# Two half slabs per call instead of one in the running sums of |W|, in an attention and ternary FFN layer on eight cores

## The chip, the cores and the metric

One Trainium2 chip, all eight cores. Each core runs the same program on its own data; two cores share one of the four batch elements and take alternate blocks of 128 query rows. The cores exchange nothing. The metric is device time in microseconds of the slowest core.

## The reference, cut to what matters

```python
def ternary_quant(w):
    scale = jnp.mean(jnp.abs(w)) + EPS            # one number per matrix
    q = jnp.clip(jnp.round(w / scale), -1.0, 1.0) * scale
    return w + jax.lax.stop_gradient(q - w)

# attention: T = D = 2048, 16 heads of 128, mask multiplied onto the scores
scores = jnp.einsum('bthd,bshd->bhts', q, k) * tril
attn = softmax(scores / T ** 0.5)
x = x + layernorm(einsum('bhts,bshd->bthd', attn, v) @ Wo)
# FFN: W_up, W_gate, W_down of 8192 x 2048, ternary
hidden = silu(h @ wu.T) * (h @ wg.T)
x = x + layernorm(hidden @ wd.T)
```

The scale of each of the three FFN matrices is the mean of |W| over the whole matrix, 64 MB each in float32. So the FFN can't begin to quantize before every element of its matrices has been read once for the sum, and then each is read again for the product.

## The kernel before

The program runs in stages, and each engine has its own instruction list in the order in which the code emits its sections (`sec`, replayed at L1617, so that all rows have that line). Waits are on semaphores by buffer; an engine that waits holds everything behind it.

1. Layer norm of x and transposes, then the Q projection (16 column blocks).
2. Eight groups (`emit_group`, L796) of two heads. A group has a K stage (two projections of 2048 rows), a V stage (16 steps `st` of 128 rows, each 16 matmuls of 256 columns and one cast by DVE), and then two heads (`emit_head`, L874). The Wv columns of the next group are loaded by 16 DMAs on POOL's queue (`load_wvg`, L782) when the V stage has ended, so beside the first head; Wk goes out after the K stage.
3. A head runs over 16 chunks of 128 keys, with 1024 query columns at the first two chunks and 128 at the last two. For each chunk: scores on PE (`emit_S`, two chunks ahead), a mask multiply on DVE over 128 columns, Exp on ACT, then two products on PE that add up the denominator and the output. A head ends with a DVE add on the denominator (`den_f`), ACT's Ln and Exp on it, and a DVE cast.
4. 16 divisions of the heads by their denominators, loaded back through SP's queue.
5. The rest of the |W| sums, the scales, the Wo projection, the second layer norm, the FFN, the last layer norm.

The |W| sums are spread over stages 1 to 3 by `emit_abs` (L647). It takes work from two lists. `W_down` is 64 slabs for ACT: one DMA of 128x2048 float32 (1 MB) and one Abs with an accumulator. `W_up` and `W_gate` are 128 slabs for DVE, each in two halves: half 0 issues the 1 MB DMA on SP's queue and reduces the first 1024 columns, half 1 reduces the others and adds the two sums. All slabs go in turn into two buffers, `xtA` and `xtB` (L273). A load waits until the reduces of the slab before it in that buffer are done.

`emit_abs(2)` after each Q block (L780) and each K projection (L801) takes all 64 ACT slabs. `emit_abs(1, which="dve")` takes one half slab of DVE's list: after every fourth step of a V stage (L839) and after every second chunk of a head (L962), there after the chunk's mask and Exp and before its last two products. `emit_abs(len(abs_sched))` (L1098) takes what is left, after stage 4. Then `absP` is summed on DVE, over partitions by a small matmul, and the scales are made.

Of the kernel before, what the change touches and what calls it, by code (L numbers as in the profile page):

```python
# [170 lines left out]
def build_program(p: Par, debug=False):  # L171
# [215 lines left out]
    def next_qreg():  # L387
        r = qkv8[qkv_rr[0] % 8]
        qkv_rr[0] += 1
        return r  # L390
# [39 lines left out]
    with nc.Block() as blk:  # L430

        def sec(engname):
            def runner(fn):
                fn(recs[engname], W[engname])
            return runner
# [282 lines left out]
        def load_w_halves(dram, nb, pair, deps=()):  # L718
            dma_in("gpsimd", pair[0], pair[0].ap[:, :], dram[nb][:, 0:p.D // 2], deps)
            dma_in("gpsimd", pair[1], pair[1].ap[:, :], dram[nb][:, p.D // 2:p.D], deps)  # L720
# [45 lines left out]
        def kpair(ki):  # L766
            return wpairs[(p.DC + ki) % 2]
# [14 lines left out]
        def load_wvg(gi):  # L782
            h0 = gi * p.NG
            qwv = qof(wvg, "i")

            @sec("gpsimd")
            def _(g, w):
                wvg.wr(w)
                tk = None
                for dc in range(p.DC):  # L790
                    tk = qwv.inc(g.dma_start(
                        out=wvg.ap[:, dc * gw:(dc + 1) * gw],
                        in_=WvR[dc][:, h0 * 128:h0 * 128 + gw]))
                wvg.note_write(tk)

        def emit_group(gi):  # L796
            h0 = gi * p.NG
            for hh in range(p.NG):
                emit_proj_mms(h0 + hh, Kg, hh * p.T, h_T, p.T,
                              kpair(gi * p.NG + hh))  # L800
                emit_abs(2)  # L801
            for hh2 in range(p.NG):
                ki2 = (gi + 1) * p.NG + hh2
                if ki2 < nK:
                    load_w_halves(WkL, ki2, kpair(ki2))

            if gi == 0:
                load_wvg(0)

            for st in range(p.TT):  # L810
                reg = next_qreg()

                @sec("tensor")
                def _(t, w, st=st, reg=reg):
                    wvg.rd(w)
                    h_T.rd(w)
                    reg.wr(w)
                    hT = h_T.ap.rearrange("p (c t) -> p c t", c=p.DC)
                    ins = None
                    for dc in range(p.DC):  # L820
                        ins = t.matmul(reg.ap[:, 0:gw],
                                       hT[:, dc, st * 128:(st + 1) * 128],
                                       wvg.ap[:, dc * gw:(dc + 1) * gw],
                                       start=(dc == 0), stop=(dc == p.DC - 1))
                    tk = eP.inc(ins)
                    reg.note_write(tk)
                    wvg.note_read(tk)
                    h_T.note_read(tk)

                @sec("vector")  # L830
                def _(v, w, st=st, reg=reg):
                    reg.rd(w)
                    Vg.wr(w)
                    tk = eV.inc(v.tensor_copy(Vg.ap[:, st * gw:(st + 1) * gw],
                                              reg.ap[:, 0:gw]))
                    reg.note_read(tk)
                    Vg.note_write(tk)
                if st % 4 == 3:
                    emit_abs(1, which="dve")  # L839

            @sec("tensor")
            def _(t, w):
                U_b.rd(w)
                Vg.rd(w)
                psDen.wr(w)
                ins = None
                for c in range(p.TT):
                    ins = t.matmul(psDen.ap[0:p.TT, 0:gw],
                                   U_b.ap[:, c * p.TT:(c + 1) * p.TT],
                                   Vg.ap[:, c * gw:(c + 1) * gw],  # L850
                                   start=(c == 0), stop=(c == p.TT - 1),
                                   skip_group_check=True)
                tk = eP.inc(ins)
                psDen.note_write(tk)
                U_b.note_read(tk)
                Vg.note_read(tk)

            @sec("vector")
            def _(v, w):
                psDen.rd(w)  # L860
                vsufT.wr(w)
                tk = eV.inc(v.tensor_copy(vsufT.ap[:, :], psDen.ap[0:p.TT, 0:gw]))
                psDen.note_read(tk)
                vsufT.note_write(tk)

            if gi + 1 < p.NGRP:
                load_wvg(gi + 1)

            for hh in range(p.NG):
                emit_head(gi, hh)  # L870
# [3 lines left out]
        def emit_head(gi, hh):  # L874
# [56 lines left out]
            for ci, c in enumerate(chunks):  # L931
                cols, sbufs, s_ap, tbufs, t_ap = alloc[ci]

                @sec("vector")
                def _(v, w, c=c, cols=cols, sbufs=sbufs, s_ap=s_ap):
                    for b in sbufs:
                        b.rd(w)
                    masks_b.rd(w)
                    tk = eV.inc(v.tensor_tensor(s_ap[:, cols - 128:cols],
                                                s_ap[:, cols - 128:cols],  # L940
                                                masks_b.ap[:, c * 128:(c + 1) * 128],
                                                ALU.mult))
                    sbufs[-1].note_write(tk)
                    masks_b.note_read(tk)

                @sec("scalar")
                def _(s, w, cols=cols, sbufs=sbufs, s_ap=s_ap, tbufs=tbufs,
                      t_ap=t_ap):
                    for b in sbufs:
                        b.rd(w)  # L950
                    for b in tbufs:
                        b.wr(w)
                    tk = eA.inc(s.activation(t_ap, s_ap[:, 0:cols], AF.Exp))
                    for b in sbufs:
                        b.note_read(tk)
                    for b in tbufs:
                        b.note_write(tk)

                if ci + 2 < len(chunks):
                    emit_S(ci + 2)  # L960
                if ci % 2 == 0:
                    emit_abs(1, which="dve")  # L962

                @sec("tensor")
                def _(t, w, ci=ci, c=c, cols=cols, tbufs=tbufs, t_ap=t_ap):
                    for b in tbufs:
                        b.rd(w)
                    ones128.rd(w)
                    Vg.rd(w)
                    if ci == 0:  # L970
                        psDen.wr(w)
                        psOH.wr(w)
                    first = (ci == 0)
                    ins = None
                    for qb in range((cols + 511) // 512):
                        wdt = min(512, cols - qb * 512)
                        ins = t.matmul(psDen.ap[:, qb * 512:qb * 512 + wdt],
                                       ones128.ap[:, :],
                                       t_ap[:, qb * 512:qb * 512 + wdt],
                                       start=first, stop=False,  # L980
                                       skip_group_check=True)
                    tden = eP.inc(ins)
                    for qb in range((cols + 511) // 512):
                        wdt = min(512, cols - qb * 512)
                        ins = t.matmul(
                            psOH.ap[:, qb * 512:qb * 512 + wdt],
                            Vg.ap[:, c * gw + hh * 128:c * gw + (hh + 1) * 128],
                            t_ap[:, qb * 512:qb * 512 + wdt],
                            start=first, stop=False, skip_group_check=True)
                    tpv = eP.inc(ins)  # L990
                    psDen.note_write(tden)
                    psOH.note_write(tpv)
                    for b in tbufs:
                        b.note_read(tpv)
                    ones128.note_read(tden)
                    Vg.note_read(tpv)
# [57 lines left out]
        for gi in range(p.NGRP):  # L1054
            emit_group(gi)
# [612 lines left out]
```

How the kernel before makes its waits and increments, by code:

```python
    def inc(self, instr):  # L108
        instr.then_inc(self.sem, self.step)
        self.cnt += self.step
        return Tok(self.sem, self.cnt)
# [7 lines left out]
    def wait(self, *toks):  # L119
        for t in toks:
            if t is None:
                continue
            k = t.sem.num
            if self.hw.get(k, 0) < t.val:
                self.eng.wait_ge(t.sem, t.val)
                self.hw[k] = t.val
# [283 lines left out]
        def then_inc(self, sem, step):  # L410
            self.incs.append((sem, step))
            return self
# [4 lines left out]
        def wait_ge(self, sem, val):  # L417
            self.calls.append(("w", sem, val))
# [1185 lines left out]
        @sec("sync")  # L1604
        def _(sy, w):
            for ctr in dma_ctrs.values():
                if ctr.cnt:
                    sy.wait_ge(ctr.sem, ctr.cnt)
# [2 lines left out]
            def cb(eng):  # L1611
                for e in rec.calls:
                    if e[0] == "w":
                        eng.wait_ge(e[1], e[2])
                    else:
                        _, m, a, k, incs = e
                        ins = getattr(eng, m)(*a, **k)
                        for sem, step in incs:
                            ins.then_inc(sem, step)
```

## Time and profile before

| | us |
|---|---|
| median of the two runs shown (3523.75 and 3603.57) | 3563.66 |
| the profiled execution, its own time | 3363.0 |
| its span, core 4, the slowest | 3361.5 |
| span of the fastest core (core 0) | 3328.6 |

In that execution the engines of core 4 were busy: PE 2511.4 us (75% of the span), DVE 1467.1 (44%), ACT 1103.2 (33%), POOL 314.4 (9%). The mean granted clock of TensorE was 0.870 of 2.4 GHz; over the cores it was 0.863 to 0.888. DMA moved 498 MB at a mean of 148 GB/s. By the windows of the trace the stages lie so: layer norm and Q up to 393 us, the eight groups to 1260, the divisions to 1317, the rest of the sums and the scales to 1508, Wo and the second layer norm to about 1880, then the FFN.

How to read it: shares of busy time are averages over stages with different limits, so a change in one stage is read from that stage's rows. A row of the timeline gives the start and the length of an instruction, and in brackets how long its engine had been idle before it and what ended that.

### The profile page before, as it was taken

To read this page: it belongs to the slowest core of one execution; us is meant where nothing else is said; L and a number is where in the kernel's file an instruction comes from. 1 tells how busy PE (TensorE), PEld (TensorE's weight loads), DVE (VectorE), ACT (ScalarE), POOL (GpSimd) and SP (SyncE) were. 2 spreads that over 40 slices of the span, in tenths; PEclk is the share of its full clock that TensorE was granted. 3 is DMA by queue.
4 is the path that set the end of the run, shared out by engine and by line. 5 is a ranking of instruction groups with operands and counts; after the bars stand their busy time and mean duration, and the time that the engine had idled before them with its cause. 6 is when DMAs were issued, how large, how long until landed. Compare 5 with 4: busy or idle time off the path is not lost.

```text
span 3361.5 us, 37146 instructions; the slowest of 8 cores (3328.6 to 3361.5 us)
## 1 busy us (share of the span) xinstructions
PE 2511.4 (75%) x11940; PEld 1244.1 (37%) x12132; DVE 1467.1 (44%) x2124; ACT 1103.2 (33%) x1221; POOL 314.4 (9%) x593
## 2 busy tenths in 40 slices
PE   3567778988898886006632899999999999999990
PEld 2432345534554452002212344444444444444440
DVE  4521144445444554660143545444454545353535
ACT  3443222233223320000024634435352525261612
POOL 1001111011110100001110101001010101010100
PEclk8568989888998895559975999999999999999995
DMA  4469855465555623762333735445363626271714
GB/s 128 141 201 238 203 132 154 138 184 154 144 146 163 188 101 107 271 237 41 41 91 125 232 126 156 146 126 176 100 194 91 191 82 212 65 216 61 211 51 163
DMA packets 136957, 498.20 MB, mean 148 GB/s; under 512 B 15728, under 2 KB 40304, under 8 KB 112192
## 3 DMA queue, kind: packets, MB, share of 16 engines
q1 hardware_dynamic: 54176, 297.89, 26.3%
q0 software_dynamic: 82592, 197.93, 23.4%
q8 instruction: 103, 1.69, 0.2%
q14 instruction: 86, 0.70, 0.1%
HBM read 512.46 MB, written 16.84 MB: 157 GB/s over the span
## 4 chain that ended last, share of the span: by engine, by line
PE 44%; DMA 18%; DVE 17%; issue 10%; ACT 9%; DVEq 0%; POOL 0%; ACTq 0%; POOLq 0%; SPq 0%
PE R L1617 44%; DVE arena_d L1617 5%; DMA arena_x<-GateL 4%; DVE arena_b L1617 4%; ACT qmC L1617 4%; DVE absP L1617 3%; DMA wqkD<-WqL 3%; DVE stripB L1617 2%; ACT stripA L1617 2%; ACT arena_d L1617 2%; DMA hbufB<-WoR 2%; DMA arena_x<-xs 2%; DVE stats L1617 2%; DMA arena_x<-UpL 2%; DMA arena_x<-xq 1%
## 5 line engine op out<-in xcount | busy, mean ns | idle before, releaser
L1617 PE MATMUL R<-arena_c,arena_d 128*128 128x512 bf16 x4382 | 1005.7, 379 | 113.2 <-DVE arena_d L1617 36.3
L1617 PEld LDWEIGHTS R<-arena_c,arena_d 128*128 128x128 bf16 x4480 | 432.4, 99 | 674.4 <-issue 190.0
L1617 PE MATMUL R<-arena_b,arena_d 128*128 128x512 bf16 x2007 | 446.2, 382 | 19.0 <-DVE arena_d L1617 16.9
L1617 DVE TENSOR_REDUCE absP<-arena_x 128x1 f32<-128x1024 f32 x256 | 306.1, 1211 | 97.1 <-DMA arena_x<-GateL 53.6
L1617 ACT ACTIVATE arena_d<-arena_x,s_up 128x1024 bf16<-128x1024 f32 x128 | 146.3, 1143 | 609.0 <-DVE arena_d L1617 597.8
L1617 PEld LDWEIGHTS R<-arena_b,arena_d 128*128 128x128 bf16 x2048 | 201.0, 98 | 264.2 <-issue 27.5
L1617 DVE CAST arena_d<-R 128x256 bf16<-128x256 f32 (+1 forms) x192 | 98.6, 513 | 343.2 <-PE R L1617 343.2
L1617 ACT ACTIVATE stripA<-R 128x256 bf16<-128x256 f32 (+5 forms) x128 | 86.3, 674 | 473.0 <-PE R L1617 353.7
L1617 PE MATMUL R<-arena_d,arena_a 128*128 128x256 bf16 x2048 | 227.4, 274 | 12.6 <-DMA arena_d<-WvR 12.6
L1617 DVE TENSOR_TENSOR down_acc<-down_acc,R 128x2048 f32<-128x2048 f32 x56 | 128.1, 2287 | 233.0 <-PE R L1617 233.0
L1617 DVE TENSOR_TENSOR arena_d<-arena_d,qmC 128x1024 bf16<-128x1024 bf16 x128 | 88.6, 692 | 314.3 <-ACT qmC L1617 314.3
L1617 PEld LDWEIGHTS R<-arena_d,arena_a 128*128 128x128 bf16 x2048 | 201.5, 98 | 39.1 <-issue 13.1
L1617 PE MATMUL R<-ident_b,arena_x 128*128 128x128 f32 x352 | 85.0, 422 | 160.3 <-ACT arena_x L1617 105.0
L1617 ACT ACTIVATE arena_x<-arena_x 128x2048 f32<-128x2048 f32 x64 | 122.0, 1906 | 151.3 <-DMA arena_x<-DownR 151.3
L1617 ACT ACTIVATE arena_d<-arena_x,s_gate 128x1024 bf16<-128x1024 f32 x128 | 146.0, 1141 | 57.2 <-DVE arena_d L1617 57.2
L1617 ACT ACTIVATE rstdA<-mvA,epsb 128x1 f32<-128x1 f32 x14 | 4.1, 291 | 487.6 <-DVE mvA L1617 487.6
L1617 PE MATMUL R<-absP,onescol 128*1 128x6 f32 x2 | 0.2, 170 | 189.6 <-DVE absP L1617 189.6
L1617 PEld LDWEIGHTS R<-ident_b,arena_x 128*128 128x128 f32 x352 | 67.8, 221 | 177.2 <-issue 177.0
L1617 DVE TENSOR_TENSOR arena_d<-arena_d,stripA 128x1024 bf16<-128x1024 bf16 x128 | 87.9, 687 | 94.0 <-ACT stripA L1617 94.0
L1617 POOL DMA_DIRECT2D arena_x<-GateL x128 | 68.8, 538 | 639.3 <-ACT stripA L1617 461.0
L1617 POOL DMA_DIRECT2D arena_x<-DownR x128 | 67.9, 531 | 582.6 <-DVE stripB L1617 575.1
L1617 PE MATMUL R<-hbufA,arena_b 128*128 128x512 bf16 x249 | 68.7, 407 | 58.2 <-DMA hbufA<-WoR 46.3
(160 smaller groups left out, 2806.2 us busy)
## 6 DMA issues: line engine op xcount, KB each, us to landing
arena_x<-DownR SPq DMA_DIRECT2D x64, 1024.0 KB, 6.7
arena_x<-UpL SPq DMA_DIRECT2D x64, 1024.0 KB, 5.3
arena_x<-GateL SPq DMA_DIRECT2D x64, 1024.0 KB, 5.4
arena_x<-UpL SPq DMA_DIRECT2D x128, 512.0 KB, 4.8
arena_x<-GateL POOLq DMA_DIRECT2D x128, 512.0 KB, 4.5
arena_x<-DownR POOLq DMA_DIRECT2D x128, 512.0 KB, 6.3
arena_d<-WvR POOLq DMA_DIRECT2D x128, 64.0 KB, 6.8
arena_x<-xs SPq DMA_DIRECT2D x11, 512.0 KB, 4.7
```

The lines of the kernel that those rows point to most:

```text
L1617: ins = getattr(eng, m)(*a, **k)
```

## The change

In the V stage and in the heads each call of `emit_abs` for DVE now takes two half slabs, that is one whole slab: one load and both reduces behind each other. The other calls, the lists, the two buffers and the queues are as before.

```diff
@@ emit_group, V stage
                 if st % 4 == 3:
-                    emit_abs(1, which="dve")
+                    emit_abs(2, which="dve")
@@ emit_head
                 if ci % 2 == 0:
-                    emit_abs(1, which="dve")
+                    emit_abs(2, which="dve")
```

`emit_abs(n)` does `n` steps and ends when both lists are empty.

## Rows read from the trace of the kernel before

**Rows 1.** Page, the span in 40 slices (84 us each): busy tenths of PE.
```profile
PE   3567778988898886006632899999999999999990
```

**Rows 2.** Page, groups: engine, output<-input, count | busy us, mean ns | idle, releaser.
```profile
L1617 DVE TENSOR_REDUCE absP<-arena_x 128x1 f32<-128x1024 f32 x256 | 306.1, 1211 | 97.1 <-DMA arena_x<-GateL 53.6
...
L1617 PE MATMUL R<-absP,onescol 128*1 128x6 f32 x2 | 0.2, 170 | 189.6 <-DVE absP L1617 189.6
```

**Rows 3.** Timeline after stage 4: start, length, engine, instruction [idle before].
```profile
1316.92 2.34 DVE L1617 TENSOR_REDUCE absP<-arena_x 128x1 f32<-128x1024 f32 x2
...
1319.35 0.33 SPq L1617 DMA_DIRECT2D arena_x<-UpL  x1
...
1324.29 2.35 DVE L1617 TENSOR_REDUCE absP<-arena_x 128x1 f32<-128x1024 f32 x2 [2.21 <-DMA arena_x<-UpL]
...
1499.11 2.35 DVE L1617 TENSOR_REDUCE absP<-arena_x 128x1 f32<-128x1024 f32 x2 [1.16 <-DMA arena_x<-GateL]
...
1501.56 0.16 DVE L1617 TENSOR_TENSOR absP<-absP 128x1 f32<-128x1 f32 x1
```

**Rows 4.** Windows: length, busy us by engine, granted clock, DMA share, GB/s.
```profile
862.00:892.00 30.00, 29.04 (x266) 25.72 (x265) 12.12 (x23) 0.00 (x0) 2.38 (x5) 1.00 0.22 54
893.00:915.00 22.00, 13.92 (x73) 6.03 (x74) 14.85 (x30) 9.97 (x16) 6.15 (x12) 0.94 0.96 244
915.00:941.00 26.00, 19.77 (x81) 8.03 (x83) 17.70 (x32) 14.37 (x21) 0.50 (x1) 0.76 0.55 195
1312.00:1500.00 188.00, 3.61 (x5) 0.98 (x3) 120.87 (x144) 0.00 (x0) 0.00 (x0) 0.50 0.78 269
```

**Rows 5.** Timeline, start of first heads, fourth and fifth group.
```profile
788.50 0.33 SPq L1617 DMA_DIRECT2D arena_x<-UpL  x1
...
798.61 1.22 DVE L1617 TENSOR_REDUCE absP<-arena_x 128x1 f32<-128x1024 f32 x1 [3.28 <-DMA arena_x<-UpL]
...
890.68 8.46 POOL L1617 DMA_DIRECT2D arena_d<-WvR  x16 [26.88 <-PE R L1617]
...
891.95 0.33 SPq L1617 DMA_DIRECT2D arena_x<-GateL  x1
...
893.86 1.21 DVE L1617 TENSOR_REDUCE absP<-arena_x 128x1 f32<-128x1024 f32 x1
...
900.69 1.22 DVE L1617 TENSOR_REDUCE absP<-arena_x 128x1 f32<-128x1024 f32 x1 [1.81 <-DMA arena_x<-GateL]
...
903.52 0.33 SPq L1617 DMA_DIRECT2D arena_x<-GateL  x1
...
910.03 1.22 DVE L1617 TENSOR_REDUCE absP<-arena_x 128x1 f32<-128x1024 f32 x1 [1.16 <-DMA arena_x<-GateL]
```

**Rows 6.** Timeline: between the heads (fifth group), end of a second head (sixth).
```profile
911.56 1.21 DVE L1617 TENSOR_REDUCE absP<-arena_x 128x1 f32<-128x1024 f32 x1
...
916.75 1.20 DVE L1617 TENSOR_REDUCE absP<-arena_x 128x1 f32<-128x1024 f32 x1
...
1043.09 1.21 DVE L1617 TENSOR_REDUCE absP<-arena_x 128x1 f32<-128x1024 f32 x1
```

**Rows 7.** Timeline of DVE: first reduces and denominators, groups one, six, eight.
```profile
460.39 1.21 DVE L1617 TENSOR_REDUCE absP<-arena_x 128x1 f32<-128x1024 f32 x1
...
506.37 1.21 DVE L1617 TENSOR_TENSOR den_f<-R,counts_b 1x1024 f32<-1x1024 f32 x1 [1.03 <-PE R L1617]
...
999.99 1.21 DVE L1617 TENSOR_REDUCE absP<-arena_x 128x1 f32<-128x1024 f32 x1
...
1046.24 1.21 DVE L1617 TENSOR_TENSOR den_f<-R,counts_b 1x1024 f32<-1x1024 f32 x1 [1.08 <-PE R L1617]
...
1215.96 1.21 DVE L1617 TENSOR_REDUCE absP<-arena_x 128x1 f32<-128x1024 f32 x1
...
1235.04 1.21 DVE L1617 TENSOR_TENSOR den_f<-R,counts_b 1x1024 f32<-1x1024 f32 x1 [1.01 <-PE R L1617]
...
1259.23 1.21 DVE L1617 TENSOR_TENSOR den_f<-R,counts_b 1x1024 f32<-1x1024 f32 x1 [1.08 <-PE R L1617]
```

## The prediction

> **What bounds the kernel now.** I read the page's slices first. TensorE is busy in most of them, but two slices near the middle of the span are empty on PE [rows 1]. The page's groups say what ended that idle time: the small matmul that sums `absP` over the partitions waited 189.6 us for DVE, and the group that DVE was in is the `|W|` reduce, 256 times 1.21 us [rows 2]. The timeline of the stretch shows it whole: the first of 96 reduces (48 slabs) starts at 1316.92 and the last column is summed at 1501.56 + 0.16, so 184.8 us [rows 3]. PE does next to nothing there (3.61 us in 188 us, granted clock 0.50), and DVE is busy for only 120.87 us of it [rows 4]. So neither engine is the limit; the loop of a buffer is. There are two buffers. A load is issued when the second reduce of a slab ends, 2.43 us after the first began (1316.92 to 1319.35), and that buffer is read again at 1324.29, 4.94 us later [rows 3]. From the third slab (1324.29) to the 48th (1499.11) there are 45 steps: 174.82 / 45 = 3.885 us a slab. A loop of two slabs is 7.77 us, which leaves 7.77 - 2.43 = 5.34 us from issue to landing in the steady state. The other stages matter only where these 48 slabs go: the V projections and the heads.
>
> **The change, part by part.** Counted from the code: before, a group's V stage takes 4 half slabs and each of its two heads 8, so 20 a group and 160 of 256 in eight groups; 96 stay for the end, as the trace shows. After, a group takes 8 + 2 x 16 = 40. Six groups take 240. The seventh takes 8 in V and the last 8 in the first four calls of its first head. Its second head, the whole eighth group and the end have none left.
>
> *The end.* All 184.8 us go; the scale chain behind it stays and starts when the 16 divisions by the denominators are done. **-184.8**.
>
> *The V stages.* A call now costs two reduces and the 0.16 us add instead of one reduce. DVE is busy 12.12 us of 30 us there, five reduces among them [rows 4]; four more are 4.8 us. PE has eight PSUM quarters to run ahead in, and the calls are some 7 us apart, above 3.885. Hidden: **0**. Without that cover it would be 4.8 us a group. On SP's queue the 48 loads now stand ahead of the 16 small loads of denominators, which come after all groups either way; POOL's queue issues what it did.
>
> *The heads, first six groups.* Here a call waits for a whole new slab, and DVE takes its work in order: behind a waiting reduce stand the mask of the next chunk, and so its Exp on ACT, and so its two products on PE. DVE's own work per call is 2.59 us for the slab and about 0.6 us for the rest (14.85 us in a first head [rows 4], less eight reduces and four adds, over eight calls), 3.2 us: below 3.885, so the buffer loop sets the pace wherever nothing else slows it.
>
> What is slower: at the start of a first head the 16 Wv loads go out (890.68), and DMA is 0.96 busy in that head against 0.78 at the end [rows 4, 5]. One slab issued then took 891.95 to 900.69, 8.74 us; the slowest 788.50 to 798.61, 10.1; one issued late in that transfer 903.52 to 910.03, 6.51 [rows 5]. Step by step from the first reduce of the first head, t = 0. Slab 0 is there (prefetched in V): 0 to 2.4. Slab 1 is issued at -0.7 (before: 893.86 - 891.95 = 1.9 ahead, less the reduce put before it), lands 8.0, done 10.4. Slab 2, issued 2.4, lands about 12 (10.1 would give 12.5), done 14.4. Slab 3, issued 10.4, lands 16.5, done 18.9. From there with 5.3 us to landing: slab 4 done at 22.1, 5 at 26.6, 6 at 29.8, 7 at 34.4. Between heads DVE needs 916.75 - (911.56 + 1.21) = 3.98 us for a mask, the denominator and the cast [rows 6], so slab 8 starts at 38.4; then 40.8, 43.8, 48.5, 51.5, 56.2, 59.3, 64.0, and slab 15 is done at 67.0. The denominator of the second head follows 1.94 us after the last reduce (1046.24 - 1043.09 - 1.21) [rows 6, 7]: 69.0 us. Before, the same stretch was 506.37 - 460.39 = 46.0 us in the first group and 1046.24 - 999.99 = 46.25 us in the sixth [rows 7]; I take 45.5 for all six. (69.0 - 45.5) x 6 = **+141**.
>
> *What is left lighter.* In the eighth group a first head took 1235.04 - 1215.96 = 19.1 us and a second 1259.23 - 1235.04 = 24.2 [rows 7], with eight reduces (9.7 us) each. Without them ACT comes next: 9.97 us of Exp in a head [rows 4], and 4 us around the denominator. I take 13 and 16.5 us (estimates; not below 10 and 14): -6.1 and -7.7, the latter for the seventh group's second head too. The seventh group's first head still has four slabs in its worst stretch, +5 by the steps above (18.9 us for half a head). Together **-16.5**.
>
> *TensorE's clock.* PE waits more in the heads. In a second head, where it already pauses, the granted clock was 0.76; in the V stage, where it never does, 1.00 [rows 4]. At half clock throughout, a first head's 13.92 us of PE at 0.94 would be 26 us, still under 34. Only the first two calls of a head, with the longest chunks, need more than 3.885 us of PE (6 x 1024 columns at 1.2 GHz is 5.1 us, then 4.5): at most 1.8 us a head, 22 us in 12.5 heads. The slack of 0.7 us per call eats most of it; I take **+8**, bounds 0 and 22. A rule of the Trainium skill speaks against this change here (TensorE: Matmul & The Clock Gate, HAM oscillation): bursts of matmuls with waits for DMA between them fall back to the half clock. The 0.76 agrees; by the rule alone the term would be the full 22 us and the sum 14 us worse.
>
> **Sum:** -184.8 + 0 + 141 - 16.5 + 8 = -52 us. The profiled execution took 3363.0 us (span 3361.5), so 3311. The two runs shown have a median of 3563.66, 6% above the profiled one, so the same 52 us are taken off there: **3512 us**, 1.5% less. Less than 2% is about what a measurement of this kernel can't tell from no change. The point in one sentence: 48 slabs leave a place where each cost 3.9 us and go where each still costs about 3.
>
> **Rivals.** The number that decides is the time from issue to landing in the heads: 1 us of it is 0.5 us a slab, and 13 slabs in six groups feel it (78), so 39 us in the sum.
>
> *Shorter loads (faster).* Every load lands in the 4.94 us of the one at 1319.35 [rows 3]: 0.2 x 78 = -16; the half clock costs nothing, -8; and free heads at ACT's floor (10 and 14 us) give 3 + 2.5 + 2.5 = -8. Sum -84, 3480 us, 2.4% faster. For it: in a second head DMA was only 0.55 busy with four slabs [rows 4], so a load there meets little else. Against it: 5.34 was the mean over 45 steps with nothing else on the queues. The Trainium skill's fit (DMA: Bandwidth & Descriptors, Anatomy of one DMA: some 2.0 us plus bytes over 436 GB/s, for the GpSimd path) gives 4.4 us for 1 MiB, an estimate; that would be 37 us more off. The trace does not agree: 4.94 is its shortest here.
>
> *Longer loads (no change).* 6.51 us as late in the Wv transfer [rows 5]: 1.17 x 39 = +46, sum -6, 3557 us.
>
> *All loads as slow as beside Wv (slower).* 8.74 us in both heads: 3.4 x 39 = +133, sum +81, 3645 us, 2.3% slower. It decides against the change from 6.7 us on (zero gain), and for over 2% from about 8.5. For it: a first head already has DMA at 0.96 with four slabs, and gets eight. Against it: at the end the engines were 0.78 busy for 188 us on 48 slabs, 3.05 us of them each, and Wv is 0.96 x 22 - 4 x 3.05 = 9 us; 16 x 3.05 + 9 = 58 us fit in the 69, and in a second head the share was 0.55 [rows 4].
>
> That the work isn't moved is no case: the order is fixed in code, and 256 halves fit in 320 places.
>
> **How the numbers follow.** The forecast 0.45, shorter loads 0.30, longer loads 0.16, slow as beside Wv 0.09. The forecast's own range is 3490 to 3535 (landing 4.9 to 5.8, clock 0 to 22). The overall range reaches to the cases on both sides and takes in that the runs shown differ by 80 us: 3455 to 3590. The forecast's lower edge just touches 2%, so faster 0.32, same 0.60, slower 0.08.
>
> **What would show it.** In the profile after: the stretch between the last division and the scale chain gone, and the matmul on `absP` waiting next to nothing; reduces of `absP` ending within the seventh group; first reduce to second denominator near 69 us in six groups, with DVE's idle time there put down to `UpL` and `GateL`; DVE waits of some 0.7 us per call and 5.3 us landings; V stages still under 30 us; the eighth group's heads at 13 to 17 us; granted clock in the heads below 0.76. Wrong would be landings under 5 or over 6.5 us, heads that are paced by DVE or PE, or V stages that grow.

## The result, and the profile after

| | us |
|---|---|
| before, median (39 runs) | 3361.41 |
| after, median (40 runs) | 3338.05 |
| ratio after to before, 95% interval | 0.9932 [0.9918, 0.9946] |
| profiled execution after, its span (core 3, the slowest) | 3324.39, 3322.8 |

The change makes the kernel 23 us faster, 0.7%, where the sum gave 52 us; 3338 us lies below the whole stated range of 3455 to 3590. The range failed first of all at its base, the 3563.66 us of two runs: the median over 39 runs is 3361.41, next to the profiled execution's 3363.0, and the sum put on that gives 3311 us. Some executions of this program, those two runs among them, are in a slower state in which the cores of a die get a lower clock, and the ratios here and the times of the experiments leave such executions out.

The page of after, two lines of its slices: the hole in PE is gone (slices 17 and 18, empty before, now hold the eighth group's heads and the divisions), but in slices 8 to 14, within the groups, six of seven digits of PE are lower than in [rows 1].

```profile
PE   3567778578686787976613999999999999999980
PEclk7579888798797888969955999999999999999995
```

The instructions on `absP` in after: all reduces end at 1265.3, within the seventh group, and DVE waited 102 us in all for slabs.

```profile
L1617 DVE TENSOR_REDUCE absP<-arena_x x256: 1196/1209/1221, 419.3 to 1265.3; 128x1 f32<-128x1024 f32 x128
...
  DMA arena_x<-GateL: 66.9, 41
...
  DMA arena_x<-UpL: 35.3, 30
```

The timeline behind the divisions shows what took the place of [rows 3]: the scale chain starts as the last division ends, and the matmul on `absP` waits 4.59 us instead of 189.6.

```profile
1455.81 1.22 DVE L1617 TENSOR_TENSOR arena_b<-arena_b,R 128x1024 bf16<-128x1024 bf16 x1 [2.26 <-PE R L1617]
...
1456.95 0.19 DVE L1617 TENSOR_SCALAR bc_sb<-absP 128x64 f32<-128x64 f32 x1
...
1460.23 0.19 PE L1617 MATMUL R<-absP,onescol 128*1 128x6 f32 x2 [4.59 <-DVE absP L1617]
```

The windows of after, columns as in [rows 4] (length, busy us of PE, weight loads, DVE, ACT, POOL, granted clock, DMA share, GB/s): first and second head of the sixth group (core 3), then of the eighth, from `vsufT` to the first denominator and from there to the second; the eighth has no slabs.

```profile
1117.00:1154.00 37.00, 17.57 (x68) 6.79 (x68) 24.65 (x39) 10.53 (x18) 1.58 (x4) 0.70 0.83 257
1154.00:1188.00 34.00, 19.48 (x78) 8.01 (x79) 24.18 (x40) 11.75 (x19) 0.46 (x1) 0.70 0.69 247
1364.98:1380.68 15.70, 13.75 (x74) 5.86 (x72) 5.21 (x17) 10.30 (x16) 0.00 (x0) 1.00 0.00 1
1380.68:1401.25 20.57, 16.72 (x76) 6.73 (x74) 6.94 (x18) 12.28 (x18) 0.48 (x1) 0.83 0.01 1
```

A head with eight slabs takes 34 to 37 us, PE is busy for some 18 of them at a granted clock of 0.70, DVE for 24. So neither is the limit. The timeline of the sixth group's two heads says what is: a load goes out when the reduces before it in its buffer end, and DVE waits for its landing.

```profile
1113.27 2.33 DVE L1617 TENSOR_REDUCE absP<-arena_x 128x1 f32<-128x1024 f32 x2
...
1158.19 0.33 SPq L1617 DMA_DIRECT2D arena_x<-GateL  x1
...
1164.00 2.34 DVE L1617 TENSOR_REDUCE absP<-arena_x 128x1 f32<-128x1024 f32 x2 [0.73 <-DMA arena_x<-GateL]
...
1166.42 0.33 SPq L1617 DMA_DIRECT2D arena_x<-GateL  x1
...
1172.32 2.35 DVE L1617 TENSOR_REDUCE absP<-arena_x 128x1 f32<-128x1024 f32 x2 [1.39 <-DMA arena_x<-GateL]
...
1184.00 1.21 DVE L1617 TENSOR_TENSOR den_f<-R,counts_b 1x1024 f32<-1x1024 f32 x1 [1.08 <-PE R L1617]
```

From 1158.19 to 1164.00 are 5.81 us, from 1166.42 to 1172.32 5.90, and over the six loads of the second head the mean is 5.6. First reduce to second denominator is 1184.00 - 1113.27 = 70.7 us, where [rows 7] had 46.0 and 46.25.

Where the 185 us went, in one execution of each kernel. A head's length is taken from the cast of `vsufT` (DVE's last cast of a V stage, some 0.75 us before the first reduce) to the first denominator, and from there to the second:

| | forecast | core 4 (slowest before) | core 3 (slowest after) | mean of the eight cores |
|---|---|---|---|---|
| the end (last division to the scales) | -184.8 | -185.0 | -187.8 | -185.7 |
| heads, groups one to six | +141 | +150.0 | +165.7 | +160.7 |
| heads, seventh group | -2.7 | +13.4 | +16.5 | +15.0 |
| heads, eighth group | -13.8 | -7.6 | -6.8 | -7.3 |
| K and V stages, groups two to eight | 0 | -4.3 | -2.2 | -3.4 |
| divisions | 0 | -2.2 | -1.9 | -1.8 |
| clock, measured only within the heads above | +8 | | | |
| sum | -52 | -35.7 | -16.5 | -22.5 |

The mean of the eight cores comes close to the 23 us of the medians. Single cores differ: after, the heads are alike (71.2 us a group on core 4 and 71.9 on core 3); before they were not (46.2 and 44.3, mean 44.6). What lies ahead of the first group's heads isn't in the table: it moved by -29 to +10 us from core to core, and but for the first group's V stage the change doesn't touch it.

### The profile page after: what moved, and what is told of

Its sections match the earlier page's. It is cut to its first block, busy times and chain, and to the rows that moved or that the text cites. A ratio compares the mean times of both kernels' runs of the same rounds, so it can differ in the third digit from the quotient of the medians.

```text
span 3322.8 us, 37317 instructions; the slowest of 8 cores (3298.1 to 3322.8 us)
## 1 busy us (share of the span) xinstructions
PE 2545.9 (77%) x12132; PEld 1249.0 (38%) x12132; DVE 1466.3 (44%) x2124; ACT 1101.2 (33%) x1221; POOL 314.0 (9%) x593
## 4 chain that ended last, share of the span: by engine, by line
PE 43%; DMA 20%; DVE 18%; issue 9%; ACT 9%; POOL 1%; DVEq 0%; ACTq 0%; POOLq 0%; SPq 0%
PE R L1617 43%; DMA arena_x<-GateL 8%; DVE arena_d L1617 5%; DVE absP L1617 4%; DVE arena_b L1617 4%; ACT qmC L1617 4%; DVE stripB L1617 2%; ACT stripA L1617 2%; ACT arena_d L1617 2%; DVE stats L1617 2%; DMA hbufB<-WoR 2%; DMA arena_x<-xs 2%; DMA wqkD<-WqL 1%; DMA hbufA<-WoR 1%; DMA wqkB<-WqL 1%
## 5 line engine op out<-in xcount | busy, mean ns | idle before, releaser
L1617 PE MATMUL R<-arena_c,arena_d 128*128 128x512 bf16 (+3 forms) x4480 | 1024.0, 382 | 151.0 <-ACT stripB L1617 50.4
L1617 DVE TENSOR_REDUCE absP<-arena_x 128x1 f32<-128x1024 f32 x256 | 299.6, 1211 | 102.5 <-DMA arena_x<-GateL 66.9
L1617 PE MATMUL R<-arena_d,arena_a 128*128 128x256 bf16 x2048 | 227.8, 275 | 16.5 <-DMA arena_d<-WvR 16.5
L1617 ACT ACTIVATE stripB<-R 128x128 bf16<-128x128 f32 (+5 forms) x128 | 79.7, 622 | 220.1 <-DVE R L1617 186.6
L1617 PE MATMUL R<-stripB,ones 128*128 128x512 bf16 (+1 forms) x192 | 62.9, 386 | 96.1 <-ACT stripB L1617 95.5
L1617 PE MATMUL R<-stripA,ones 128*128 128x512 bf16 x192 | 65.9, 401 | 63.9 <-ACT stripA L1617 63.9
```

The source lines that it names most:

```text
L1617: ins = getattr(eng, m)(*a, **k)
```

## The experiments

Each is told against the kernel before, in runs on the same chip. Theory: in the heads the loop of a two-buffer load, issue to landing and reduce, sets the pace, V hides its slabs, and the seventh group's surprise is ACT work that falls into a head. Rivals: DVE's work or its order is the pace; the DMA engines are; V is slowed.

### e1: ACT's list kept out of DVE's calls

```diff
-                elif abs_state["next_act"] < len(abs_sched_act):
+                elif which != "dve" and \
+                        abs_state["next_act"] < len(abs_sched_act):
```

> The changed kernel, with emit_abs for DVE no longer taking slabs of ACT's list when its own list is empty. Theory: in the trace after, the last four ACT slabs (W_down) fell into the second half of the seventh group's first head, where Exp waits behind them; that head should go from 38 to 40 us to about 26, and the eighth K stage takes the four slabs back for about 2 us. Some 11 us less than the changed kernel, 35 less than before (ratio about 0.990). Rival: that head is slow because of the Wv loads and its four DVE slabs; then it stays above 35 us and the time stays at the changed kernel's (0.993).

Measured: 0.9897 [0.9874, 0.992], median 3329 us. First what it removes. In the seventh group's first head of after, from the timeline:

```profile
1260.73 14.68 SPq L1617 DMA_DIRECT2D arena_x<-DownR  x4
...
1268.29 1.91 ACT L1617 ACTIVATE arena_x<-arena_x 128x2048 f32<-128x2048 f32 x1
...
1273.01 1.91 ACT L1617 ACTIVATE arena_x<-arena_x 128x2048 f32<-128x2048 f32 x1 [2.72 <-DMA arena_x<-DownR]
...
1277.04 0.30 DVE L1617 TENSOR_TENSOR R<-R,arena_d 128x128 f32<-128x128 f32 x1 [7.05 <-PE R L1617]
...
1279.96 1.91 ACT L1617 ACTIVATE arena_x<-arena_x 128x2048 f32<-128x2048 f32 x1 [2.19 <-DMA arena_x<-DownR]
...
1285.41 1.21 DVE L1617 TENSOR_TENSOR den_f<-R,counts_b 1x1024 f32<-1x1024 f32 x1 [1.01 <-PE R L1617]
```

When DVE's list is empty, the call with `which="dve"` goes on to the third branch of `emit_abs` and takes ACT's slabs: loads of `W_down` go out from 1260.73 on, and ACT, which takes its work in order, has four Abs (1.9 us each) between its Exps, two of them after a wait for their load (2.72 and 2.19 us). DVE then waits 7.05 us for PE's scores, which wait for an Exp. The head ends at 1285.41, 39.5 us after its `vsufT`. In e1 the same head:

```profile
1257.28 0.41 DVE L1618 CAST vsufT<-R 16x256 bf16<-16x256 f32 x1
...
1283.18 1.21 DVE L1618 TENSOR_TENSOR den_f<-R,counts_b 1x1024 f32<-1x1024 f32 x1 [0.96 <-PE R L1618]
```

25.9 us, and 25.5 to 27.9 over the eight cores, against 37.3 to 40.2 in after, as expected. K and V of the eighth group stay at 59.0 us though they have the four slabs back. The two kernels were not measured side by side and their intervals overlap; the gain is shown by the head itself, 12 us on average over the cores.

### e2 and e3: one half of the change alone

e2 has the two half slabs per call in V alone, e3 in the heads alone.

```diff
 e2, in emit_head:              e3, in emit_group, V stage:
-    emit_abs(2, which="dve")   -    emit_abs(2, which="dve")
+    emit_abs(1, which="dve")   +    emit_abs(1, which="dve")
```

> Only the V stages take two half slabs per call, the heads one as before. 16 of the 48 slabs leave the end. Theory (V hides the work): 16 x 3.9 = 62 us less than before, ratio about 0.981; V stages stay under 30 us, the end shrinks from 185 to about 123 us. Rival (DVE's reduces delay the V stages): up to 4.9 us a group is given back, 39 us, ratio about 0.993.

> Only the heads take two half slabs per call, V one as before: 36 halves a group, so that seven groups pay. Theory (the buffer loop paces the heads): seven groups of heads at about 71 us, +25 to +27 each, against 185 for the end and some 9 in the eighth group: between -20 and 0 us, ratio 0.994 to 1.000. Rival (heads hide most of it): 60 us or more less.

Measured: e2 0.9816 [0.9788, 0.9843], e3 0.9965 [0.9940, 0.9989]. e2 from the last division to the scales:

```profile
1313.92 1.22 DVE L1617 TENSOR_TENSOR arena_b<-arena_b,R 128x1024 bf16<-128x1024 bf16 x1 [1.91 <-PE R L1617]
...
1442.81 0.15 DVE L1617 COPY sc_misc<-R 1x6 f32<-1x6 f32 x1 [0.45 <-PE R L1617]
```

1442.81 - 1313.92 = 128.9 us, against 189.8 before on core 4 by the same two rows: 61 us for 16 slabs, 59 as a mean of the eight cores. K and V together take 61.8 us a group in e2 and 61.7 before (means of the eight cores). So the K and V stages got no longer, and V alone gives more than twice what the whole change gives. Not all of it is free: the heads of e2, which were not changed, take 46.4 us a group over the eight cores against 44.6 before, on six cores more and on two as before; why isn't shown.

e3, the seventh group on core 3, `vsufT` and second denominator:

```profile
1257.06 0.41 DVE L1617 CAST vsufT<-R 16x256 bf16<-16x256 f32 x1 [0.99 <-PE R L1617]
...
1332.89 1.21 DVE L1617 TENSOR_TENSOR den_f<-R,counts_b 1x1024 f32<-1x1024 f32 x1 [1.08 <-PE R L1617]
```

75.8 us, and 71.5 to 73.5 in the six before it, against 43.2 to 45.5 before: all seven groups pay some 28 us on this core for eight slabs more, 26.5 as a mean of the eight, and what the end gives back is all but used up, as expected. Put together for the whole change: of the 48 slabs of the end, net 12 went to V (8 halves in seven groups for 4 in eight) and made its stages no longer. The other 36 went to the heads, and all heads together cost 160.7 + 15.0 - 7.3 = 168 us more (mean of the eight cores), 4.7 us a slab. At the end they had cost 185.7 / 48 = 3.9. So the gain is V's, and the heads give some 29 us of it back; without ACT's slabs in the seventh group (12 us, e1) they would still cost (168 - 12) / 36 = 4.3 a slab.

### e4: a third buffer

```diff
-    den_fA = sb("den_fA", (1, p.TQ))
-    den_fB = sb("den_fB", (1, p.TQ))
+    xtD = sb("xtD", (128, 2 * p.TQ))
+    den_fA = Buf(xtD.ap[0:1, 0:p.TQ])
+    den_fB = Buf(xtD.ap[0:1, p.TQ:2 * p.TQ])
+    link_pair(xtD, den_fA)
+    link_pair(xtD, den_fB)
@@ emit_abs, both places
-    buf = xtA if i % 2 == 0 else xtB
+    buf = (xtA, xtB, xtD)[i % 3]
```

(on e1)

> e1_strict with a third slab buffer (on the space of the two denominator rows, which are first used after the groups). Theory (loop of two buffers sets the pace): with three the loop gives (5.4 + 2.4) / 3 = 2.6 us a slab, below DVE's 3.2 and the DMA engines' 3.05, so second heads go from 34 to about 28 us and first heads from 37 to about 33: 10 us a group, 60 us less than e1_strict, ratio about 0.972. Rival (the DMA engines or the memory are the limit, so landing gets longer with three loads under way): heads stay within 3 us a group, ratio about 0.985 to 0.990.

Measured: 3288 us in one run, against 3328 to 3337 for e1 on the same chip; no interval. The heads are the measure. The sixth group on core 7, the slowest:

```profile
1098.59 0.41 DVE L1621 CAST vsufT<-R 16x256 bf16<-16x256 f32 x1
...
1159.66 1.21 DVE L1621 TENSOR_TENSOR den_f<-R,counts_b 1x1024 f32<-1x1024 f32 x1 [1.43 <-PE R L1621]
```

61.1 us, against 72.2 (37.9 + 34.3) in e1 on its slowest core; over cores and the first six groups 57 to 64 against 69 to 75, means 60.5 and 71.7. Nothing but the number of buffers differs, so the loop was the pace. The windows of that group's two heads say what comes next:

```profile
1098.00:1130.00 32.00, 17.04 (x78) 7.09 (x76) 24.56 (x44) 9.65 (x16) 6.52 (x13) 0.84 1.02 289
1130.00:1160.00 30.00, 18.29 (x76) 7.03 (x74) 25.50 (x43) 11.85 (x18) 0.50 (x1) 0.78 0.78 284
```

In the first head the DMA share is 1.02, 289 GB/s: the DMA engines are busy all the time. In the second it is 0.78, and DVE is busy 25.5 of 30 us.

The time fell by some 41 us where 60 were expected, though the heads of seven groups are 74 us shorter (mean of the eight cores). The third buffer also serves ACT's slabs in the Q stage, and there it costs: the first K projection's cast comes at 398.0 us instead of 377.9 (means of the eight cores). Windows of the Q stage and the issues of one Wq piece (KB each, median us to landing, 215 to 400 us), core 3, e1 and then e4:

```profile
250.00:300.00 50.00, 37.51 (x164) 15.94 (x163) 7.51 (x10) 18.02 (x18) 5.34 (x10) 0.97 1.00 256
wqkD<-WqL POOLq DMA_DIRECT2D x7, 256.0 KB, 9.2
...
250.00:300.00 50.00, 35.18 (x128) 13.86 (x128) 5.65 (x8) 20.03 (x20) 3.49 (x8) 0.83 1.00 282
wqkD<-WqL POOLq DMA_DIRECT2D x7, 256.0 KB, 15.4
```

The DMA engines were already full there with two buffers. With three slabs under way the weights of Q take longer to land, PE gets through 128 products instead of 164, and Q ends later. A third buffer used in the groups alone was not tried.

### e5: the reduces without the loads

```diff
-    dma_in("sync", buf, buf.ap[:, :], src[ec])
+    if ec == 0:
+        dma_in("sync", buf, buf.ap[:, :], src[ec])
```

(on e1, for `W_up` and `W_gate`)

> e1_strict, but the slabs of W_up and W_gate are not loaded after the first ec: the same reduces run on what stands in the buffers, so the scales are not those of the weights. All of DVE's work is there and none of its waits for DMA. Theory (the heads of the changed kernel wait for loads, not for DVE): a call is 2.6 us for the slab and 0.6 for the rest, so a second head is 8 x 3.2 + 2.5 = 28 us and the two heads together about 54, 17 us a group less than e1_strict, 100 us in all, about 3230. Rival (DVE in its fixed order is already the pace, waits only fill gaps): heads stay above 65 us. If the two heads come out near the 60 us of e4_three_buffers, those were paced by DVE and no longer by DMA.

Measured: 3220 us in one run, no interval. The sixth group on core 7, the slowest:

```profile
1043.18 0.41 DVE L1619 CAST vsufT<-R 16x256 bf16<-16x256 f32 x1
...
1097.37 1.21 DVE L1619 TENSOR_TENSOR den_f<-R,counts_b 1x1024 f32<-1x1024 f32 x1 [1.08 <-PE R L1619]
```

54.2 us (25.6 + 28.6), as expected. All of DVE's work is in it, so DVE's order costs at most 54.2 - 45 = 9 us a group over before, and the wait for loads the rest: 71.7 - 54.2 = 17 us a group. It also places e4: its first heads (31 us) are above DVE's pace of 25.6 and held by loads, its second heads (30) nearly at DVE's 28.6.

### e6: no Ln and Exp on the denominators

```diff
-    t1 = eA.inc(s.activation(den_f.ap[:, :], den_f.ap[:, :], AF.Ln))
-    t2 = eA.inc(s.activation(den_f.ap[:, :], den_f.ap[:, :], AF.Exp, scale=-1.0))
```

(on e1)

> e1_strict without ACT's Ln and Exp on the denominators (they are stored as sums, so the output is scaled wrongly). Tests why a second head without slabs took 20.6 us where 16.5 was forecast. Theory: the first Exp of the second head queues behind that Ln and Exp, PE pauses about 4 us at the boundary and then runs at the half clock for the first chunks; without them a second head of the eighth group takes 16 to 17 us. Rival: the cast and the denominator's add on DVE, or the half clock for another reason, set it: 20 us stay.

Measured: 3332 us in one run, no interval. The run asks why a second head without slabs took 20.6 us where 16.5 was forecast. In after's eighth group (timeline; the same product of PE in either head, and the two denominators):

```profile
1368.00 0.59 PE L1617 MATMUL R<-stripA,arena_d 128*128 128x512 bf16 x2
...
1380.68 1.21 DVE L1617 TENSOR_TENSOR den_f<-R,counts_b 1x1024 f32<-1x1024 f32 x1 [1.03 <-PE R L1617]
...
1385.35 0.91 PE L1617 MATMUL R<-arena_c,arena_d 128*128 128x512 bf16 x2 [3.35 <-ACT stripA L1617]
...
1386.90 1.06 PE L1617 MATMUL R<-stripA,arena_d 128*128 128x512 bf16 x2
...
1401.25 1.21 DVE L1617 TENSOR_TENSOR den_f<-R,counts_b 1x1024 f32<-1x1024 f32 x1 [1.03 <-PE R L1617]
```

1401.25 - 1380.68 = 20.6 us; the same two 512-column products of the first chunk took 0.59 us in the first head (1368.00) and 1.06 us in the second (1386.90), so PE is at 1.2 GHz at the second head's start, after 3.35 us in which it stood between the heads. By the windows above, the granted clock is 1.00 in the first head and 0.83 in the second; PE is busy 16.72 us there instead of 13.75, 3.0 us more for the same products, and stands 1.9 us longer. These two make up the 4.9 us between the heads. e6, the same two denominators:

```profile
1385.08 1.21 DVE L1609 TENSOR_TENSOR den_f<-R,counts_b 1x1024 f32<-1x1024 f32 x1 [0.96 <-PE R L1609]
...
1404.00 1.21 DVE L1609 TENSOR_TENSOR den_f<-R,counts_b 1x1024 f32<-1x1024 f32 x1 [0.96 <-PE R L1609]
```

18.9 us here and a mean of 19.0 over the eight cores (17.5 to 20.1), against 20.4 in e1 (19.5 to 20.7). So Ln and Exp are some of it, and not the most: the theory of this run, 16 to 17 us, falls. The larger part is PE's busy time at the lower clock, read from the windows; a run with that clock alone changed was not made.

### e7 to e10: where the slabs should go

All four have three buffers and e1's rule, no rest at the end, and one half slab per call in the heads, as before. They differ in slabs per K stage, V stage and head: e7 4, 8, 2; e8 4, 6, 3; e9 2, 6, 4; e10 4, 4, 4.

```diff
@@ emit_proj_mms, after the cast of block tb (K only)
+    if scale_buf is None and tb % 2 == 1:      # e9: tb == 3
+        emit_abs(2, which="dve")
@@ emit_group, V stage
-    if st % 4 == 3:
+    if st in (1,3,5,7,9,11,13,14):             # e7; e8, e9: (2,4,7,9,11,14)
+    if st in (3, 6, 9, 12):                    # e10
@@ emit_head
-    if ci % 2 == 0:
-        emit_abs(2, which="dve")
+    if ci in (1, 4, 7, 10):                    # e7; e8: (0,2,4,6,8,10)
+    if ci % 2 == 0:                            # e9, e10
+        emit_abs(1, which="dve")
```

> A version made from the findings: three slab buffers, ACT's list kept apart, and DVE's 128 slabs moved to where DVE is idle: 4 per K stage, 8 per V stage, 2 per head. Theory: K and V stages hide them (61 to 63 us together as before), two heads of a group fall from 45 to about 40 us, the end goes: 185 + 8 x 5 = 225 us less than before, about 3140, ratio about 0.934. Rival: DMA is too full in K and V (12 + 4 slabs and Wk in 57 us are 55 us of the engines), so the stages grow by 4 us a group or more: ratio 0.943 or above.

> As e7_spread_v8_h2, with 6 slabs per V stage and 3 per head. Theory: K and V have room, heads about 42 us: 185 + 8 x 3 = 209 us less than before, ratio about 0.938. If DMA is too full in the V stage of e7_spread_v8_h2, this one is the faster of the two.

> As e8_spread_v6_h3, with two slabs less per K stage and one more per head (2 per K, 6 per V, 4 per head). In e8 the two heads took 38.5 us a group, 2 above heads without slabs, but K and V together grew from 61.5 to 66 to 69 us. Theory (there the stages wait for slabs, DMA being too full): K and V fall back to 62 to 64 us, heads rise to 39 to 41, some 3 us a group less, 3160 us, ratio about 0.940. Rival (the K and V stages grew for another reason, as DVE's order): no change from e8.

> As e9_spread_k2_v6_h4, with 4 slabs per K stage and 4 per V stage. It tells which of the two stages does not take more. Theory (K is the tight one: it has ACT's four slabs and the Wk loads too): K and V stay at 65 us or more and the time is 15 to 25 us above e9. Rival (V with six slabs is the tight one): this one is the faster.

The lengths are of groups two to eight for K and V and of all groups for the heads, over the eight cores (e9: cores 0 to 3).

| | us; ratio to before | K and V, mean | two heads, mean |
|---|---|---|---|
| e7 | 3233 to 3238; 0.9594 [0.9493, 0.9696] | 67 to 79, 71.9 | 37 to 39, 38.4 |
| e8 | 3185, 3186; no interval | 60 to 72, 66.9 | 37 to 39, 38.4 |
| e9 | 3207, one run; no interval | 62 to 71, 66.5 | 40 to 42, 41.3 |
| e10 | 3178 to 3189; 0.9429 [0.9383, 0.9476] | 61 to 67, 62.3 | 40 to 43, 41.3 |

The heads came out about as expected, or better. K and V did not: e7, e8 and e9 missed there. In e9, with two slabs less in K than e8, K and V stayed where they were, as its rival said, and of e10's two forms the rival held. K takes its four slabs, and V with six is the tight one. e10's last call also stands two steps earlier in the V stage than e8's (12 and 14), so number and place are not told apart. e8, fifth group's second denominator to sixth group's `vsufT`, and then the same of e10, sixth to seventh:

```profile
950.03 1.21 DVE L1623 TENSOR_TENSOR den_f<-R,counts_b 1x1024 f32<-1x1024 f32 x1 [1.03 <-PE R L1623]
...
1017.69 0.41 DVE L1623 CAST vsufT<-R 16x256 bf16<-16x256 f32 x1 [3.81 <-PE R L1623]
```

```profile
1047.73 1.21 DVE L1623 TENSOR_TENSOR den_f<-R,counts_b 1x1024 f32<-1x1024 f32 x1 [1.03 <-PE R L1623]
...
1108.36 0.41 DVE L1623 CAST vsufT<-R 16x256 bf16<-16x256 f32 x1 [2.38 <-PE R L1623]
```

67.7 us, near e8's mean, against 60.6, the shortest of e10. Why six are too many shows in a V stage of e9 (core 0, granted clock 0.895; its longest K and V, 69.3 us), rows of SP, DVE and PE:

```profile
761.49 28.11 PE L1623 MATMUL R<-arena_d,arena_a 128*128 128x256 bf16 x256
...
762.43 2.34 DVE L1623 TENSOR_REDUCE absP<-xtD 128x1 f32<-128x1024 f32 x2
...
764.85 0.33 SPq L1623 DMA_DIRECT2D xtD<-UpL  x1
...
767.29 0.33 SPq L1623 DMA_DIRECT2D arena_x<-UpL  x1
...
773.82 2.35 DVE L1623 TENSOR_REDUCE absP<-xtD 128x1 f32<-128x1024 f32 x2 [6.32 <-DMA xtD<-UpL]
...
795.88 3.57 PE L1623 MATMUL R<-arena_d,U_b 128*16 128x256 bf16 x16 [6.28 <-DVE arena_d L1623]
```

V begins at 761.49 with no slab in store. The first load goes out at 764.85, only as the reduces of K's last slab (762.43 + 2.34) free its buffer; the next two follow at 765.33 and 767.29, as ACT's last two slabs give up theirs. So DVE waits 6.32 us at its first call and then runs slab after slab without a gap to catch up (773.82 to 795). PE's 256 products of V are not slowed, they have PSUM to run ahead in, but the next product needs the last cast and waits 6.28 us. With four slabs V has room to catch up: the same wait, over the eight V stages on core 2, in e8 and then in e10:

```profile
  DVE arena_d L1623: 58.4, 8
...
  DVE arena_d L1623: 16.0, 8
```

As means of the eight cores it is 52 us in e8, 14 in e10 and 8 before, so this wait is what e8's K and V have more.

e10 is the fastest version with an interval: 5.7% less than before. e8 and e10 can't be told apart by these runs. Both also carry e4's later end of Q: their first K cast comes at 391 us (means of the eight cores), against 376 before.

## Why the prediction was right or wrong

Three steps failed: the base that the sum was put on, the seventh group's term, which took emptied calls for free, and the size of the heads' term. The mechanism of the heads, the loop of two buffers, held.

**The base: wrong.** Every term was read from an execution of 3363.0 us, and the sum was then taken off a median of two runs, 3563.66. The text saw the 6% between them and did not ask which was the usual time; 39 runs put it at 3361.41. On the base of 3363.0 the sum forecasts 3311, and 3338 was measured; the lines below are about that difference.

**The end: right.** -184.8 forecast, -185.0 on the same core, -185.7 as a mean of the eight. That the loop of two buffers is the pace was shown for the heads (e4, e5), not apart for the end.

**The V stages: right.** 0 forecast; K and V went down by 3.4 us in all, and e2 shows no lengthening with V alone.

**The heads of six groups: right in mechanism, small in size.** 69.0 us forecast from first reduce to second denominator, 70.8 measured (mean of the eight cores), with landings of 5.6 us in the second heads rather than 5.3. The other side was off by as much: 45.5 us before was right on core 4, the slowest (45.4), but the mean of the eight cores was 43.9. The term was +141, or +149 with the +8 for the clock, which falls within the heads; it came out at +160.7.

**The seventh group: wrong, and it is a step of counting.** The prediction counts DVE's 256 halves and stops there; it calls the rest of the calls empty. `emit_abs` with an empty DVE list doesn't return, it falls through to ACT's list. Forecast -2.7, measured +15.0; e1 takes 12 us of it back. The +5 forecast for the first head's four slabs is borne out by e1 (26.5 us there, 21.1 before, means of the eight cores); the rest is the second head, 20.3 us in e1 where 16.5 was forecast. The text ahead of the prediction itself says that `emit_abs` ends when both lists are empty.

**The eighth group: half.** -13.8 forecast, -7.3 measured: 15.7 and 20.6 us for the heads, for 13.75 (the forecast 13 and the 0.75 from `vsufT`) and 16.5. The second head's start at 1.2 GHz was left out; e6 shows that the ACT work at the boundary is a smaller part.

**The clock.** The granted clock in the heads fell to 0.70, as the 0.76 in [rows 4] let expect; its price was not measured apart. The Trainium skill (TensorE: Matmul & The Clock Gate, HAM oscillation) is borne out as to the direction: the heads with waits run at a mean between the two levels. K stages did not get longer.

**The rivals.** Shorter loads: no, 5.2 to 5.9 us. All loads as slow as beside Wv: no, the second heads are free of that. Longer loads: its sum of -6 lies nearer to the measured -23 than the forecast's -52 does, but not for its reason, since landings in the second heads were not 6.51. These were separated rightly by the landing time, and none contained the list that falls through. The Trainium skill's fit (DMA: Bandwidth & Descriptors, Anatomy of one DMA), 4.4 us for a slab of 1 MiB (an estimate), doesn't agree with the 5.2 to 5.9 measured here; the measurement decides. The shortest landing in the end of before was a little under the 4.94 that the prediction names: a slab issued at 1490.51 was read at 1495.34, 4.83 us later.

## What to carry to other kernels

Before work is spread over stages, take for each stage the pace of its own loop (buffers, time to landing, the work on a slab) and what the stage has to spare; here V took 12 slabs without getting longer, and the heads took 36 at more than they had cost where they stood (4.7 us a slab for 3.9). Waiting for a load inside an engine's list delays all that stands behind it, so a third buffer (11 us a group) or a stage with slack is worth more than a denser schedule. But a third buffer lengthened the stage in which DMA was already full, by 20 us here, so count each stage that uses the buffers. And read what a scheduler does when its list is empty, and put a sum on the run it was made from.

## What the runs showed of the hardware

The 16 DMA engines of a core reached a share of 1.02 at 289 GB/s in a first head of e4, with three slab buffers beside the Wv pieces; with two buffers the same head had 0.83 at 257 GB/s (after). That head then took some 31 us instead of 37: with two buffers it was the loop of a buffer that held it, with three the engines are full. A full share is not one byte rate: in the Q stage it was 1.00 at 256 GB/s in e1 and 1.00 at 282 in e4. Whether the engines or the memory behind them set the limit is not shown.
